# Similarity of half the columns, gamma weighed by GpSimd, and residual statistics on ScalarE, in a decoder layer

## The diff under test

The similarity has 256 columns: `kvS` holds the centred keys once. ScalarE scales the plain similarity by its reciprocal deviation from the same bank whose squares it took, and GpSimd multiplies the result by gamma (`sim_gamma`) before VectorE adds beta. Mean and variance of x1 come from two passes of ScalarE over each tile, each with a sum along the row (`x1_mean`, `x1_var`), with `z` as a throwaway output; VectorE only forms the two small vectors of them. The streams of all five engines have new orders, and many PSUM banks (the last argument of a step) are others. Of the new orders the diff below shows only the stretches around batch 0. In the diff `gp` is GpSimd, `act` ScalarE, `ve` and `dve` VectorE, `pe` TensorE.

```diff
-        kvS = four("kvS", [2 * DC, 2, T])
+        kvS = four("kvS", [2 * DC, T])
...
-        stats2 = two("stats2_", [P, TILES, 6])
-        mv2 = two("mv2_", [P, TILES, 2])
+        x1_nmean, x1_ss = two("x1_nmean", [P, TILES]), two("x1_ss", [P, TILES])
...
-            def kv_gamma(b):
-                gp.tensor_tensor(kvS[b][:, 1, :], kvS[b][:, 0, :], gam[:], ALU.mult).then_inc(s_kv_gamma, 1)
...
+            def sim_gamma(b, t):
+                gp.tensor_tensor(z[b % 2][:, t], z[b % 2][:, t], gam[:], ALU.mult).then_inc(s_sim_gamma, 1)
...
             k_decay(2)
-            pool.wait_ge(s_kv_centre, 1)
-            kv_gamma(1)
-            pool.wait_ge(s_kv_centre, 2)
-            kv_gamma(0)
-            w_e_low(1, 3)
-            pool.wait_ge(s_kv_centre, 3)
-            kv_gamma(3)
-            pool.wait_ge(s_kv_centre, 4)
-            kv_gamma(2)
+            pool.wait_ge(s_x1_stats, 1)
             pool.wait_ge(s_x1_T, 1)
             x1_centre(0)
             pool.wait_ge(s_sim_var, 1)
             sim_pow(0)
+            pool.wait_ge(s_sim_scale, 1)
+            sim_gamma(0, 1)
+            pool.wait_ge(s_sim_scale, 2)
+            sim_gamma(0, 0)
...
             def sim_scale(b, t, n):
-                act.activation(z[b % 2][:, t], bank(n)[:, T:], ACT.Copy, scale=sim_rs[b % 2][:, t:t + 1]).then_inc(s_sim_scale, 1)
+                act.activation(z[b % 2][:, t], bank(n)[:, 0:T], ACT.Copy, scale=sim_rs[b % 2][:, t:t + 1]).then_inc(s_sim_scale, 1)
+
+            def x1_mean(b):
+                for t in range(TILES):
+                    o = act.activation(z[b % 2][:, t], x1[b % 2][:, t], ACT.Copy, scale=-1.0 / D, accum_out=x1_nmean[b % 2][:, t:t + 1])
+                o.then_inc(s_x1_mean, 1)
+
+            def x1_var(b):
+                act.wait_ge(s_x1_mean, b + 1)
+                for t in range(TILES):
+                    o = act.activation(z[b % 2][:, t], x1[b % 2][:, t], ACT.Square, bias=x1_nmean[b % 2][:, t:t + 1],
+                                       accum_out=x1_ss[b % 2][:, t:t + 1])
+                o.then_inc(s_x1_var, 1)
...
             act.wait_ge(s_kv_T, 1)
+            kv_out(1, 5)
+            kvT_out(3, 2)
+            act.wait_ge(s_kv_centre, 2)
+            kvT_out(2, 2)
+            act.wait_ge(s_residual1, 2)
+            x1_mean(0)
+            q_out(2, 1, 6)
+            act.wait_ge(s_x1_mean, 1)
+            x1_var(0)
+            act.wait_ge(s_kv_T, 2)
             kv_out(0, 5)
-            kvT_out(2, 2)
-            kvT_out(3, 2)
-            q_out(2, 1, 6)
-            act.wait_ge(s_kv_T, 2)
-            kv_out(1, 5)
             act.wait_ge(s_x1_T, 1)
             x1T_out(0, 4)
...
             def x1_stats(b):
-                moments(stats2[b % 2], mv2[b % 2], x1[b % 2])
                 c = SIM_EPS / SIM_SCALE ** 2
-                ve.tensor_scalar(mean3[b % 2][:], mv2[b % 2][:, :, 0], 1.0 / T, None, ALU.add)
-                ve.tensor_scalar(eps_sim[b % 2][:], mv2[b % 2][:, :, 1], c, c * LN_EPS, ALU.mult, ALU.add).then_inc(s_x1_stats, 1)
+                ve.tensor_scalar(mean3[b % 2][:], x1_nmean[b % 2][:], -1.0, 1.0 / T, ALU.mult, ALU.add)
+                ve.tensor_scalar(eps_sim[b % 2][:], x1_ss[b % 2][:], c / D, c * LN_EPS, ALU.mult, ALU.add).then_inc(s_x1_stats, 1)
...
             residual1(0, 1, 4)
             residual1(0, 0, 4)
-            dve.wait_ge(s_residual1, 2)
-            x1_stats(0)
+            dve.wait_ge(s_q_out, 4)
+            q_decay(1, 0)
+            dve.wait_ge(s_kvT_out, 3)
+            kv_centre(3)
             dve.wait_ge(s_kvT_out, 4)
-            kv_centre(3)
             kv_centre(2)
             dve.wait_ge(s_q_out, 6)
             q_decay(2, 6)
+            dve.wait_ge(s_x1_var, 1)
+            x1_stats(0)
             dve.wait_ge(s_scores, 3)
             scores_decay(1, 1, 1)
+            scores_decay(1, 1, 0)
...
-            dve.wait_ge(s_sim_scale, 2)
+            dve.wait_ge(s_sim_gamma, 1)
+            sim_beta(0, 1)
+            dve.wait_ge(s_sim_gamma, 2)
             sim_beta(0, 0)
-            sim_beta(0, 1)
...
             def similarity(b, n0, n1):
                 for t in range(TILES):
                     half = slice(t * DC, (t + 1) * DC)
-                    mm = pe.matmul(bank((n0, n1)[t]), pkvT[b % 2][half, :], kvS[b][half, :, :], start=True, stop=True)
+                    mm = pe.matmul(bank((n0, n1)[t])[:, 0:T], pkvT[b % 2][half, :], kvS[b][half, :], start=True, stop=True)
                 mm.then_inc(s_similarity, 1)
...
             pe.wait_ge(s_pkv_out, 1)
-            pe.wait_ge(s_state_mask, 3)
-            pe.wait_ge(s_kv_gamma, 2)
-            similarity(0, 5, 6)
+            similarity(0, 4, 7)
             pe.wait_ge(s_scores_decay, 6)
             scores(1, 0)
...
```

More of the change, by code:

```diff
@@ L491, in _ @@
             rms_pow(2)
+            pool.wait_ge(s_sim_scale, 3)
+            sim_gamma(1, 1)
+            pool.wait_ge(s_sim_scale, 4)
+            sim_gamma(1, 0)
             pool.wait_ge(s_x2_var, 2)
@@ L497, in _ @@
             sim_pow(2)
+            pool.wait_ge(s_sim_scale, 5)
+            sim_gamma(2, 0)
+            pool.wait_ge(s_sim_scale, 6)
+            sim_gamma(2, 1)
             pool.wait_ge(s_rms_var, 4)
@@ L506, in _ @@
             sim_pow(3)
+            pool.wait_ge(s_sim_scale, 7)
+            sim_gamma(3, 0)
+            pool.wait_ge(s_sim_scale, 8)
+            sim_gamma(3, 1)
             pool.wait_ge(s_x2_var, 4)
@@ L738, in _ @@
             v_out(3, 1, 5)
+            act.wait_ge(s_residual2, 2)
+            x2_square(0, 0)
             act.wait_ge(s_x2_T, 1)
[L740 to L744, removed]
+            h3_high(0, 5)
+            act.wait_ge(s_residual1, 4)
+            x1_mean(1)
+            act.wait_ge(s_x1_mean, 2)
+            x1_var(1)
             act.wait_ge(s_top_two, 1)
@@ L747, in _ @@
             act.wait_ge(s_attend, 6)
-            att_high(2, 5)
-            att_square(2, 5)
+            att_high(2, 7)
+            act.wait_ge(s_x1_T, 2)
+            x1T_out(1, 4)
+            att_square(2, 7)
+            act.wait_ge(s_pkv_product, 2)
+            pkv_out(1, 4)
+            act.wait_ge(s_gate_T, 1)
+            gateT_out(0, 1)
+            act.wait_ge(s_qk_T, 8)
+            q_out(3, 1, 5)
             act.wait_ge(s_similarity, 2)
             sim_square(1, 0, 4)
-            sim_square(1, 1, 6)
@@ L753, in _ @@
[L753 to L756, removed]
+            sim_square(1, 1, 7)
+            q_out(3, 0, 5)
+            k_out(3, 5)
             act.wait_ge(s_sim_pow, 2)
-            sim_scale(1, 1, 6)
-            q_out(3, 0, 2)
+            sim_scale(1, 1, 7)
             sim_scale(1, 0, 4)
-            k_out(3, 2)
+            act.wait_ge(s_residual1, 6)
+            x1_mean(2)
             act.wait_ge(s_sim_beta, 3)
@@ L763, in _ @@
             softmax_exp(1, 1)
+            act.wait_ge(s_x1_T, 3)
+            x1T_out(2, 4)
             act.wait_ge(s_sim_beta, 4)
             softmax_exp(1, 0)
+            act.wait_ge(s_x1_mean, 3)
+            x1_var(2)
             act.wait_ge(s_residual2, 3)
+            x2_square(1, 1)
+            act.wait_ge(s_residual2, 4)
             x2_square(1, 0)
[L768 to L771, removed]
+            act.wait_ge(s_pkv_product, 3)
@@ L796, in _ @@
             x2_square(2, 0)
+            act.wait_ge(s_residual1, 8)
+            x1_mean(3)
+            act.wait_ge(s_x2_T, 3)
+            h3_high(2, 4)
+            act.wait_ge(s_x1_mean, 4)
+            x1_var(3)
             act.wait_ge(s_x1_T, 4)
-            x1T_out(3, 4)
+            x1T_out(3, 5)
             act.wait_ge(s_pkv_product, 4)
[L800 to L808, removed]
+            pkv_out(3, 5)
             act.wait_ge(s_top_two, 3)
             gate_exp(2)
+            act.wait_ge(s_similarity, 4)
+            sim_square(3, 1, 5)
+            sim_square(3, 0, 4)
+            act.wait_ge(s_gate_T, 3)
+            gateT_out(2, 6)
+            act.wait_ge(s_sim_pow, 4)
+            sim_scale(3, 0, 4)
+            sim_scale(3, 1, 5)
             act.wait_ge(s_sim_beta, 7)
@@ new lines, in _ @@
+            dve.wait_ge(s_sim_gamma, 3)
+            sim_beta(1, 1)
+            dve.wait_ge(s_unit_add, 3)
+            unit_add(0, 1, 0, 1)
+            dve.wait_ge(s_sim_gamma, 4)
+            sim_beta(1, 0)
+            dve.wait_ge(s_unit_add, 4)
+            dve.wait_ge(s_unit, 3)
+            unit_add(0, 2, 0, 5)
+            dve.wait_ge(s_softmax_exp, 3)
+            residual2(1, 1)
+            dve.wait_ge(s_unit_add, 5)
+            unit_add(0, 3, 0, 5)
+            dve.wait_ge(s_unit, 4)
@@ L1180, in _ @@
             scores_decay(3, 1, 1)
-            dve.wait_ge(s_unit_add, 5)
-            unit_add(0, 3, 0, 4)
-            dve.wait_ge(s_unit, 4)
-            unit_add(0, 2, 1, 7)
             dve.wait_ge(s_x2_square, 4)
             x2_var(1)
+            unit_add(0, 3, 1, 6)
+            dve.wait_ge(s_unit, 5)
+            unit_add(0, 4, 0, 7)
```

(231 more changed lines are left out.)

478 lines of the change are left out of this document (194 added, 284 removed).

## The program it belongs to

```python
# B=4, T=256, D=256; 16 heads of 16; ctx: [4, 256, 64]; 8 experts, top 2
x = x + attention(layernorm(x))                  # chunked linear attention with decay, RMS norm, @ Wo
p = layernorm(x)                                 # mean and variance over the 256 columns of each row
kv = ctx @ W_k.T + b_k                           # [B, 256, 64]
out = einsum('bij,bjd->bid', p, kv)
sim = einsum('bid,bjd->bij', out, kv) * 256 ** -0.5
sim = (sim - mean(sim)) * rsqrt(var(sim) + 1e-6) * ln_gamma + ln_beta
x = x + softmax(sim)
x = x + ffn(layernorm(x))                        # router, top-2 gates, 8 experts [256, 256], bias
```

## The kernel as it stood

| | before |
|---|---|
| time, median of 3 runs | 131.28 us (131.21 to 131.41) |
| the profiled execution's own time | 131.55 us |
| its span in the trace | 129.4 us |
| TensorE matmul busy | 121.5 us (94%) |
| VectorE busy | 109.1 us (84%) |
| ScalarE busy | 59.5 us (46%) |
| GpSimd busy | 41.5 us (32%) |
| granted TensorE clock, mean | 1.00 |

### One profiled run, no edit

One profiled execution on the slowest core, in us unless ns is written; L12 is line 12 of the kernel. 1 busy time (PEld: TensorE's weight loads), 2 busy tenths in 40 slices (PEclk: granted clock), 3 DMA queues, 4 the chain that ended last, 5 costly groups with the idle time before them and its releaser, 6 DMA issues.

```text
span 129.4 us, 2742 instructions
## 1 busy us (share of the span) xinstructions
PE 121.5 (94%) x1041; PEld 97.3 (75%) x1041; DVE 109.1 (84%) x327; ACT 59.5 (46%) x161; POOL 41.5 (32%) x54
## 2 busy tenths in 40 slices
PE   0999999999789999999999999999999999999991
PEld 0878886798576578986897668898758888888891
DVE  0786866899989889999799998999966948999982
ACT  3558998945894586413594321470134702001000
POOL 8030623999998304331320105022302020000000
PEclk9999999999999999999999999999999999999999
DMA  3999897000000000000000000010011001001102
GB/s 96 350 397 258 233 350 213 0 0 5 5 0 0 0 5 0 5 0 5 0 0 0 0 0 8 0 41 5 0 41 41 0 0 41 5 3 41 41 0 81
DMA packets 8108, 7.34 MB, mean 57 GB/s; under 512 B 2312, under 2 KB 7968, under 8 KB 7968
## 3 DMA queue, kind: packets, MB, share of 16 engines
q1 hardware_dynamic: 7952, 7.11, 17.3%
q10 hardware_dynamic: 144, 0.07, 0.4%
HBM read 6.12 MB, written 1.05 MB: 55 GB/s over the span
## 4 chain that ended last, share of the span: by engine, by line
PE 72%; POOL 8%; DMA 6%; DVE 6%; SPq 3%; ACT 1%; issue 1%
PE low L1402 28%; PE high L1402 14%; DMA xin<-in_x 6%; POOL w_e_lo L396 5%; PE high L1476 4%; PE low L1459 4%; PE high L1494 3%; PE high L1511 3%; PE high L1415 3%; PE high L1522 3%; POOL rot_b L410 3%; DVE qk L884 2%; PE high L1504 2%; PE low L1452 2%; PE low L1494 1%; DVE stats L849 1%
## 5 line engine op out<-in xcount | busy, mean ns | idle before, releaser
L996 DVE SCALAR_TENSOR_TENSOR acc<-low,gate_x,acc 128x256 f32<-128x256 f32 x46 | 21.3, 479 | 3.8 <-PE low L1402 3.3
L896 DVE TENSOR_TENSOR probs<-low,dec 128x1024 f32<-128x1024 f32 x16 | 19.0, 1216 | 1.8 <-PE low L1459 1.6
L1402 PE MATMUL low<-w_e_hi,h3T_hi 128*128 128x512 f32 (+1 forms) x54 | 16.8, 393 | 0.0
L1402 PE MATMUL low<-w_e_hi,h3T_lo 128*128 128x512 f32 (+1 forms) x54 | 16.0, 378 | 0.0
L1402 PE MATMUL low<-w_e_lo,h3T_hi 128*128 128x512 f32 (+1 forms) x54 | 16.0, 378 | 0.0
L396 POOL TENSOR_TENSOR w_e_lo<-w_e,w_e_hi 128x512 fp32r<-128x512 f32 x8 | 11.0, 1397 | 4.5 <-ACT w_e_hi L530 4.5
L1402 PEld LDWEIGHTS low<-w_e_hi,h3T_lo 128*128 128x128 f32 x54 | 9.9, 188 | 2.1
L1402 PEld LDWEIGHTS low<-w_e_hi,h3T_hi 128*128 128x128 f32 x54 | 9.1, 188 | 3.1 <-issue 1.0
L1402 PEld LDWEIGHTS low<-w_e_lo,h3T_hi 128*128 128x128 f32 x54 | 9.9, 188 | 2.1
L1459 PE MATMUL low<-qx,kT 32*128 32x256 f32 x128 | 9.2, 400 | 0.0
L1402 PE MATMUL high<-w_qkv_hi,xT_hi 128*128 128x512 f32 (+1 forms) x32 | 8.8, 357 | 0.2 <-DVE xT_lo L872 0.2
(11 more groups left out here) (165 smaller groups left out, 285.7 us busy)
## 6 DMA issues: line engine op xcount, KB each, us to landing
w_e<-in_L_ffn_We SPq DMA_DIRECT2D x2, 1024.0 KB, 6.9
xin<-in_x SPq DMA_DIRECT2D x4, 256.0 KB, 5.4
dec<-in_decay SPq DMA_DIRECT2D x1, 1024.0 KB, 7.7
out<-acc SPq DMA_DIRECT2D x8, 128.0 KB, 1.7
w_qkv<-in_L_attn_Wq SPq DMA_DIRECT2D x1, 256.0 KB, 3.4
w_qkv<-in_L_attn_Wk SPq DMA_DIRECT2D x1, 256.0 KB, 4.9
w_qkv<-in_L_attn_Wv SPq DMA_DIRECT2D x1, 256.0 KB, 5.1
cin<-in_ctx SPq DMA_DIRECT2D x1, 256.0 KB, 8.1
```

The costliest lines, as they stand in the source:

```text
L896: ve.tensor_tensor(probs[:, t, i, :], low[:, 2 * i:2 * i + 2, :].rearrange("p a n -> p (a n)"), dec[:, i, :], ALU.mult).then_inc(s_scores_ ...
L996: ve.scalar_tensor_tensor(out=acc[b % 2][:, t, :], in0=bank(n)[:, (e % 2) * D:(e % 2 + 1) * D], scalar=gate_x[b % 2][:, t, e:e + 1], in1=a ...
L1402: mm = pe.matmul(dst, a[:, c, a_cols], w[:, c, b_cols], start=(n == 0 and c == 0), stop=(n == 2 and c == KC - 1))
```

## Measured

Run time went down by 0.84%.

The changed kernel takes 130.22 us (median of 4 runs, 130.06 to 130.45) beside 131.34 us (131.21 to 131.45) for the kernel before: a ratio of 0.9916, 95% interval 0.9897 to 0.9935, or 1.1 us less. The profiled execution took 130.45 us, with a span of 128.7 us.

The account below looks back on a forecast made before the run. The prediction took TensorE to bound the kernel from about 50 to 125 us and summed 131.3 - 2.1 (shorter similarities) + 0.2 (badly placed waits) = 129.4 us, 8 times in 10 between 127.9 and 131.2.

Parts of the forecast that it names:

- VectorE's relief: VectorE loses 8 statistics of the residual sum and half of 16 aggregations, about 4 us, usable where it is nearly full.
- That TensorE bounds the kernel: From about 50 to 125 us TensorE, busy 15.00 of 15 us in every stretch, sets the time.
- The saving of 2.1 us: Four similarity products with 256 columns hold TensorE about half as long: some 0.55 us per batch, 2.1 us in all.
- the 0.55 us that it names: TensorE time saved per batch by the similarity product with 256 columns, held for 0.51 us instead of 1.06 to 1.13.
- 0.2 us back for badly placed waits: Longer softmax counts nothing where other batches and expert units fill TensorE; badly placed waits cost 0.2 us in all.
- the prediction's worst case: VectorE's scores products behind ScalarE's variance, plus longer softmax, hold TensorE 0.8 us per batch: 132.4 us; slower by over 0.2%: 0.15.
- Near 10 us of passes on ScalarE: ScalarE gains 16 passes with a sum, at 0.42 and 0.19 us, on an engine more than half free.
- The softmax chain, 1 us longer by gamma on GpSimd: Gamma's products between scaling and softmax, with two handovers, make each batch's softmax about 1 us later; other work fills TensorE.

## Review

### Why the prediction was right in direction and too large in size

The prediction was 129.4 us: 2.1 us saved on TensorE, 0.2 us given back. Measured were 130.22 us, 1.1 us less than before. The saving came out 0.4 us smaller and the loss 0.5 us larger, which together make the 0.8 us between the two.

**The main cause.** The gain comes from the similarity products of half the columns, which take 1.73 us out of TensorE's stream; 0.70 us of it was lost again around batch 0's similarity, so that the stream came out 1.1 us shorter. With 512 columns put back and all else as changed, the kernel took 131.58 us, no faster than the kernel before. But the saving needs VectorE's relief to be kept: in the orders of before, half the columns alone (gamma left out) gave 0.6 us, the statistics of the residual sum taken off VectorE alone (constants in their place) gave 0.0, and both gave 1.4. With the statistics put back on VectorE beside ScalarE's, the changed kernel took 132.14 us. TensorE is the first limit and VectorE stands close behind it; when TensorE gets earlier to a step, it can wait there for VectorE. With half the columns alone it lost 0.4 us to VectorE's product of scores and 0.28 us at one set of gates; without the statistics the loss at the gates was gone.

**That TensorE bounds the kernel.** Right for the kernel before, where taking 4 us from VectorE changed nothing. It was read from a busy share of 15.00 of 15 us, and that share does not tell what comes next: VectorE was busy for 13.8 to 14.5 us in four of the five stretches, and with half the columns alone only 0.6 of the 1.73 us was kept. The rows began at 50 us, too, and batch 0's similarity runs at 42 us, where TensorE was not full and ScalarE was far from idle. The same row for that stretch of the kernel before, with the busy us of TensorE, its weight loads, VectorE, ScalarE and GpSimd:

```profile
35.00:50.00 15.00, 14.58 (x181) 10.71 (x183) 13.51 (x30) 9.83 (x32) 9.37 (x12) 1.00 0.01 1
```

Three of the four similarities lie in the stretches that the reading covers, and there the saving was kept; the fourth does not, and there it was lost.

**The saving of 2.1 us.** It was 1.73: a similarity fell from 1.06 to 0.63 us, not to 0.51. The price had been taken from transposes of 128 columns, 0.13 us an instruction; the 256-column instruction holds TensorE for 0.16. (Four times the 0.55 us that it names is 2.2 us, not 2.1.)

**VectorE's relief, named and not counted.** It was treated as spare time. By the runs it is the condition of about 0.7 us of the gain: in the orders of before, 130.76 us with half the columns alone, 130.02 with the statistics off VectorE too.

**0.2 us back for badly placed waits.** This is the term that failed most: 0.70 us was lost around batch 0's similarity. The shape was the one of the prediction's worst case, where ScalarE's new passes hold up VectorE and TensorE, but in one batch of four: ScalarE's pass for the mean stands ahead of an output whose reader on VectorE frees a PSUM bank, and TensorE waits 0.77 us for it. TensorE's new order and banks have a part in it: in the kernel before, other products came first there and the waiting transposes used another bank. Neither of two other orders of ScalarE gained time. With the output moved ahead of the pass, the next output was late, and the time stayed at 130.21 us. With both passes of that batch moved behind TensorE's outputs, that stretch became 1.06 us shorter, the rest 1.43 us longer, and the time was 130.35 us; TensorE then waited 0.63 and 0.34 us for VectorE's products of scores, and in part because one of the passes now stood ahead of the squares that VectorE needs. In the orders of before, too, with half the columns, most of the batch 0 saving was lost: TensorE waited 0.38 us for VectorE there with statistics and without.

**Near 10 us of passes on ScalarE.** Pass and read of its sum were added up as 0.42 and 0.19 us. Their durations do sum to 10.4 us, but the read begins before the pass ends, and ScalarE's busy time rose by 7.2.

**The softmax chain, 1 us longer by gamma on GpSimd, counted as nothing.** Right: without gamma's products the changed kernel took 130.15 us.

**What stays open.** How much of the changed kernel's time is due to its new orders and banks was not tried by itself, nor was the bank of the waiting transposes. With both savings and none of the added passes the kernel in the old orders took 130.02 us; by the medians the additions and the new orders together cost about 0.2 us, and the two intervals overlap.

### What to carry to other kernels

Before a saving on the busiest engine is booked, look at the next engine's busy time in the same stretch and at what the first would wait for if it came there earlier: the saving is kept only up to that wait. Two savings on engines that stand close together need not add up; one may be worth nothing alone and half of the gain with the other. A wait that the trace names can be taken away without any gain when another one ends a little earlier: sum the stretch behind it as well. Read every stretch in which the change acts: here the one that lost the time lay ahead of the rows that were read.

### What the runs showed of the hardware

Two VectorE instructions with both inputs in SBUF took longer beside a GpSimd instruction. In the kernel with the old orders, 256 columns and no statistics, VectorE's two `kv_centre` came earlier than before and fell on GpSimd's product for the low part of the expert weights (timelines of VectorE and GpSimd):

```profile
37.94 1.72 DVE L894 SCALAR_TENSOR_TENSOR kvS<-kv_sum,kvT 128x256 f32<-128x256 f32 x2
...
37.79 1.26 POOL L398 TENSOR_TENSOR w_e_lo<-w_e,w_e_hi 128x512 fp32r<-128x512 f32 x1
```

In the changed kernel, where GpSimd had nothing to do beside most of it, the same pair took

```profile
38.28 0.75 DVE L931 SCALAR_TENSOR_TENSOR kvS<-kv_sum,kvT 128x256 f32<-128x256 f32 x2
```

1.72 us against 0.75: 1.0 us more, where 1.1 us of GpSimd's instruction were left when it began. With 512 columns and no statistics it was the same: 1.73 us, begun with 1.1 us of GpSimd's instruction left. So VectorE was hardly earlier at this place without its statistics: from the end of the residual sums to the end of the pair it took 2.3 us, against 2.4 in the kernel before, which fits that batch 0's stretch gained only 0.1 us from their absence.

The Trainium skill says in "SBUF — State Buffer", section "Who interferes with whom", that a VectorE instruction with two SBUF inputs contends with a GpSimd instruction that reads SBUF, that the port pair which they share is an exclusive lock, and that issue order decides which of them blocks. The lengths above agree with it; no run here tried the pair with GpSimd's instruction alone taken away.

The similarity's price was not in proportion to its columns: 512 columns held TensorE for 0.266 us an instruction (4.26 us by 16) and 256 columns for 0.158 (2.53 us by 16), so that half the columns saved 40% and not 50%. The 256 columns taken away were worth 0.108 us; at that price the 256 that stayed are worth as much, and by this estimate 0.05 us of each instruction does not go with the columns.
